# The attention loop of a small language-model tower, with the values product a head behind in 64-query halves and a staged projection

**Profile.** One profiled execution on the slowest core, in us unless ns is written; L12 is line 12 of the kernel. 1 busy time (PEld: TensorE's weight loads), 2 busy tenths in 40 slices (PEclk: granted clock), 3 DMA queues, 4 the chain that ended last, 5 costly groups with the idle time before them and its releaser, 6 DMA issues.

```text
span 719.5 us, 13139 instructions
## 1 busy us (share of the span) xinstructions
PE 666.7 (93%) x4615; PEld 578.9 (80%) x4615; DVE 347.6 (48%) x918; ACT 298.4 (41%) x528; POOL 142.3 (20%) x189
## 2 busy tenths in 40 slices
PE   3787999999999999999997899999985999999997
PEld 2665888888888888888885788988774889899997
DVE  3645666666666666664165822212248824222222
ACT  2372454545454545443333334444311544433331
POOL 9416111111111111130001711112102200112110
PEclk9897999999999999999999899999996899999999
DMA  5140222222222223220000001021000000110010
GB/s 188 38 88 5 46 48 44 47 44 47 44 47 44 47 44 86 60 44 15 1 1 1 1 30 30 29 58 30 30 30 1 0 1 1 30 59 29 29 45 29
DMA packets 24128, 26.86 MB, mean 37 GB/s; under 512 B 5321, under 2 KB 18385, under 8 KB 24050
## 3 DMA queue, kind: packets, MB, share of 16 engines
q0 software_dynamic: 3840, 12.59, 8.5%
q1 hardware_dynamic: 20260, 13.90, 6.5%
HBM read 12.84 MB, written 1.05 MB: 19 GB/s over the span
## 4 chain that ended last, share of the span: by engine, by line
PE 85%; DVE 9%; ACT 2%; issue 1%; POOL 1%; DMA 0%; SPq 0%; DVEq 0%; ACTq 0%; POOLq 0%
PE bank L1190 18%; PE bank L1326 17%; PE bank L1093 7%; PE bank L1095 6%; PE bank L1094 6%; PE bank L1150 6%; PE bank L1171 6%; PE bank L1172 5%; PE bank L1465 4%; PE bank L1174 1%; PE bank L1152 1%; DVE ln L790 1%; DVE stats L779 1%; PE bank L1275 1%; PE bank L1087 1%
## 5 line engine op out<-in xcount | busy, mean ns | idle before, releaser
L1326 PEld LDWEIGHTS bank<-w,arena 128*128 128x128 f32 (+1 forms) x1088 | 136.1, 187 | 18.2 <-DVE arena L970 4.8
L1326 PE MATMUL bank<-w,arena 128*128 128x128 f32 (+1 forms) x1088 | 145.6, 279 | 4.9 <-DVE arena L970 4.1
L666 ACT ACTIVATE arena<-bank 128x512 f32<-128x512 f32 x192 | 92.2, 490 | 128.7 <-PE bank L1174 88.3
L1190 PE MATMUL bank<-arena 128*128 128x96 f32 x1152 | 144.9, 276 | 0.4 <-ACT arena L666 0.4
L1190 PEld LDWEIGHTS bank<-arena 128*128 128x128 f32 x1152 | 140.6, 193 | 4.2 <-issue 0.5
L829 DVE TENSOR_REDUCE max_part<-bank 128x1 f32<-128x512 f32 (+3 forms) x128 | 73.6, 588 | 33.8 <-PE bank L1150 18.6
L715 ACT ACTIVATE arena<-bank,b 128x512 f32<-128x512 f32 (+2 forms) x96 | 51.6, 545 | 72.9 <-PE bank L1095 72.8
L1150 PE MATMUL bank<-arena_r 128*128 128x512 f32 (+1 forms) x192 | 77.0, 412 | 3.7 <-DVE max_part L829 3.0
L1171 PE MATMUL bank<-arena_r 128*128 128x512 f32 x192 | 78.4, 408 | 1.8 <-DVE arena_r L841 1.4
L970 DVE SCALAR_TENSOR_TENSOR arena<-bank,wsel_f,arena 128x128 f32<-128x128 f32 (+1 forms) x72 | 25.0, 349 | 89.0 <-PE bank L1326 88.6
L1172 PE MATMUL bank<-arena_r 128*128 128x512 f32 x192 | 67.1, 350 | 0.0
(11 more groups left out here) (202 smaller groups left out, 1116.5 us busy)
## 6 DMA issues: line engine op xcount, KB each, us to landing
arena_r<-k_high_up POOLq DMA_DIRECT2D x32, 256.0 KB, 4.0
arena_r<-arena_r POOLq DMA_DIRECT2D x16, 256.0 KB, 2.9
w<-in_w_f SPq DMA_DIRECT2D x16, 256.0 KB, 2.8
w<-in_w_g SPq DMA_DIRECT2D x16, 256.0 KB, 2.8
inverse<-in_inverse SPq DMA_DIRECT2D x1, 896.0 KB
fwd_pair<-in_fwd_pair SPq DMA_DIRECT2D x1, 768.0 KB
w_head<-in_w_qk SPq DMA_DIRECT2D x8, 64.0 KB, 1.7
hidden<-h SPq DMA_DIRECT2D x1, 512.0 KB, 3.2
```

The lines of the kernel that those rows point to most:

```text
L666: act.activation(p_t[:, s_first[c]:s_first[c] + width], st[c % 2][:, before:before + width], ACT.Exp, scale=DK ** -0.5).then_inc(probs_rea ...
L1190: mm = pe.matmul(pv[half][:, VW * (j % 4):VW * (j % 4 + 1)], p_t[:, at:at + P], v_head[b][:, i, :], start=(i == 0), stop=(i == j))
L1326: mm = pe.matmul(bank[2 + k % RING[layer]][0:rows, 0:D], hid[:, c, P * t:P * t + rows], w2[i][:, c, :], start=(c == 0), stop=(c == FC - 1))
```

**Old kernel.**

| what | value |
|---|---|
| time, median of 3 | 720.51 us (720.22 to 721.89) |
| span of the profiled execution | 719.5 us |
| TensorE matmul busy | 666.7 us, 93% |
| VectorE, ScalarE, GpSimd busy | 347.6, 298.4, 142.3 us |
| chain of waits: values product (L1190) | 18% of the span |
| the loop in the trace | about 60 to 351 us |
| TensorE idle from 95 to 360 us | 1.7 us, in five waits |
| granted TensorE clock from 95 to 345 us | 1.00 |
| f32r matmul of 384 columns behind another, start to next start (219.34 to 219.52) | 0.18 us |
| bf16 mask, start to next start (219.52 to 219.56) | 0.04 us |
| f32r matmul of 384 columns behind a mask (219.56 to 219.82) | 0.26 us |

**Reference program.**

```python
qkv = x @ W_in + b_in                      # 8 heads of 64
q, k, v = jnp.split(qkv.reshape(B, L, H, 3 * Dk), 3, axis=-1)
attn = jnp.einsum('bihd,bjhd->bijh', q, k) * scale
attn = attn * mask - NEG * (1.0 - mask)    # causal
attn = jax.nn.softmax(attn, axis=2)
res = jnp.einsum('bijh,bjhd->bihd', attn, v)
return res.reshape(B, L, H * Dk) @ W_out + b_out + x
```

**Modification.** The loop is unrolled. The values product of a head stands in the pass behind the one that makes its exponentials, so that these have two buffers. Each of its blocks becomes two matmuls, with 64 queries as weight and 66 columns streaming, that write the two partition halves of the same bank. The mask matmul of the scores with keys on the partitions is gone; GpSimd sets the masked exponentials to zero. The mask of the row maxima stays on TensorE. Queries and keys are evicted together, 128 partitions at a time, into one staging tile for the high and one for the low parts, and SyncE copies these to their places with six DMAs a head, of which row scores wait for four and the scores for the other two. The row maxima are transposed in two halves.

```diff
-VW = 96
-MAX_AT = 64
-MAX_END = MAX_AT + TB
+VW = 66
+MAX_AT = (64, 96)
+QT = 4
+HEADS = B * H
...
-        v_all = part(0, NT, H * DK)
-        o_all = part(8192, NT, H * DK)
-        p_t = part(16384, s_first[NS])
-        v_head = [part(20992 + 768 * i, TB, VW) for i in range(2)]
+        p_t = [part(4608 * i, s_first[NS]) for i in range(2)]
+        v_all = part(9216, NT, H // 2, 2 * VW)
+        mask_w = part(17664, HALF)
+        mask_b = part(18176, P // 2).bitcast(BF16)
+        ident_b = part(18304, P // 2).bitcast(BF16)
...
+            def move_parts(n):
+                b = n % B
+                low, high = slice(0, DK), slice(DK, P)
+                sp.wait_ge(qk_hi_ready, 2 * n + 2)
+                if n >= B:
+                    sp.wait_ge(scores_done, (n - B) * NS + NS)
+                sp.dma_start(query_hh[b][low, :].bitcast(F32), qk_hi[low, :].bitcast(F32)).then_inc(rows_moved[b], 16)
+                sp.dma_start(query_hh[b][high, :].bitcast(F32), qk_hi[low, :].bitcast(F32)).then_inc(rows_moved[b], 16)
+                sp.dma_start(key_hl[b][low, :].bitcast(F32), qk_hi[high, :].bitcast(F32)).then_inc(rows_moved[b], 16)
+                sp.dma_start(key_h1[b][low, :].bitcast(F32), qk_hi[high, :].bitcast(F32)).then_inc(scores_moved[b], 16)
+                sp.wait_ge(qk_lo_ready, 2 * n + 2)
+                sp.dma_start(key_hl[b][high, :].bitcast(F32), qk_lo[high, :].bitcast(F32)).then_inc(rows_moved[b], 16)
+                sp.dma_start(query_lm[b][low, :].bitcast(F32), qk_lo[low, :].bitcast(F32)).then_inc(scores_moved[b], 16)
+            def load_head(hd):
+                sp.wait_ge(w_head_split, hd * 2)
+                sp.dma_start(w_head[:], a["w_qk"][hd]).then_inc(w_head_loaded, 16)
+            for n in range(HEADS):
+                if n % B == 0 and n // B + 1 < H:
+                    load_head(n // B + 1)
+                move_parts(n)
...
+            no_share = pool.to_reg(0.0)
+            def mask_probs(n, diagonal):
+                for c in diagonal:
+                    block = p_t[n % 2][:, s_first[c]:s_first[c] + P]
+                    pool.wait_ge(probs_ready, n * NS + c + 1)
+                    pool.affine_select(block, block, pattern=[[1, P]], compare_op=ALU.is_ge, fill=no_share, base=0, channel_multiplier=-1).then_inc(probs_masked, 1)
+            def next_head(n):
+                if n // B + 1 < H:
+                    pool.wait_ge(qk_done, n * 2 + 2)
+                    split_head(hd=n // B + 1)
+            next_head(1)
+            for n in range(HEADS):
+                mask_probs(n, range(0, QT))
+                if n % B == 1:
+                    next_head(n + 2)
+                mask_probs(n, range(NS - QT, NS))
...
+                act.copy(v_all[:, t, :, 2:2 + 2 * DK], bank[v_bank(t)].rearrange("p (h d) -> p h d", d=2 * DK)).then_inc(v_ready, 1)
+            def high_parts(n, c):
                 cols = slice(HALF * c, HALF * (c + 1))
                 act.wait_ge(qk_done, n * 2 + c + 1)
...
+                if n and c == 0:
+                    act.wait_ge(rows_moved[(n - 1) % B], ((n - 1) // B + 1) * 64)
+                    act.wait_ge(scores_moved[(n - 1) % B], ((n - 1) // B + 1) * 32)
+                act.activation(qk_hi[:, cols], pj[c][:], ACT.Identity, bias=b_heads[:, n // B:n // B + 1]).then_inc(qk_hi_ready, 1)
+            def exp_head(n):
                 for c, (half, i, first, width) in enumerate(s_chunks):
...
+                    if c == 0 and n >= 2:
+                        act.wait_ge(pv_done, n - 1)
                     act.wait_ge(scores_done, n * NS + c + 1)
                     before = max(FAST - width, 0)
...
+                    act.activation(p_t[n % 2][:, s_first[c]:s_first[c] + width], st[c % 2][:, before:before + width], ACT.Exp, scale=DK ** -0.5).then_inc(probs_ready, 1)
+                    if c < 2 and n + 2 < HEADS:
+                        high_parts(n + 2, c)
...
+            def low_parts(n, c):
+                cols = slice(HALF * c, HALF * (c + 1))
+                dve.wait_ge(qk_hi_ready, n * 2 + c + 1)
+                if n and c == 0:
+                    dve.wait_ge(rows_moved[(n - 1) % B], ((n - 1) // B + 1) * 64)
+                    dve.wait_ge(scores_moved[(n - 1) % B], ((n - 1) // B + 1) * 32)
+                dve.scalar_tensor_tensor(out=qk_lo[:, cols], in0=pj[c][:], scalar=b_heads[:, n // B:n // B + 1], in1=qk_hi[:, cols], op0=ALU.add, op1=ALU.subtract).then_inc(qk_lo_ready, 1)
...
+                        to = max_part[:, 2 * (j - QT) + c:2 * (j - QT) + c + 1]
+                    dve.tensor_reduce(to, sm[m % 2][:, 0:width], AX.X, ALU.max).then_inc(rows_used, 1)
+                if end == NM:
+                    dve.wait_ge(rows_used, n * NM + NM)
+                    pairs = max_part[:].rearrange("p (j c) -> p j c", c=2)
+                    dve.tensor_tensor(max_cols[1][:, MAX_AT[1]:MAX_AT[1] + QT].unsqueeze(2), pairs[:, :, 0:1], pairs[:, :, 1:2], ALU.max).then_inc(max_ready, 1)
+            def max_rows(n, half):
+                at = slice(MAX_AT[half], MAX_AT[half] + QT)
+                dve.wait_ge(max_turned[half], n + 1)
+                to = query_lm[n % B][at, HALF * half:HALF * (half + 1)].rearrange("p (t q) -> p t q", q=P)
+                diagonal = ident[at, at].unsqueeze(2).broadcast_to([QT, QT, P])
+                dve.tensor_tensor(to, (pj[0], sm[0])[half][at, 0:P].unsqueeze(1).broadcast_to([QT, QT, P]), diagonal, ALU.mult).then_inc(max_row_ready[half], 1)
+            def divide(n, half):
+                hd, b = n // B, n % B
+                dve.wait_ge(pv_done, n + 1)
+                got = pv[half][:, 0:QT * VW].rearrange("p (t w) -> p t w", w=VW)
+                scale = o_scale[:, QT * half:QT * half + QT].unsqueeze(2)
+                odd = hd % 2
+                den_at, at = odd * DK, 2 - 2 * odd
+                dve.reciprocal(scale, got[:, :, den_at:den_at + 1]).then_inc(den_ready, 1)
+                dve.wait_ge(den_ready, 2 * n + half + 1)
+                to = v_all[:, b * TB + QT * half:b * TB + QT * half + QT, hd // 2, 2 + odd * DK:2 + odd * DK + DK]
+                dve.tensor_tensor(to, got[:, :, at:at + DK], scale.broadcast_to([P, QT, DK]), ALU.mult).then_inc(o_ready, 1)
+            def vector_step(n):
+                if n + 1 < HEADS:
+                    maxima(n + 1, 0, 1)
+                if n >= 2:
+                    divide(n - 2, 1)
+                if n + 1 < HEADS:
+                    maxima(n + 1, 1, 2)
+                if n + 2 < HEADS:
+                    low_parts(n + 2, 0)
+                if n + 1 < HEADS:
+                    maxima(n + 1, 2, 3)
+                if n + 2 < HEADS:
+                    low_parts(n + 2, 1)
+                if n + 1 < HEADS:
+                    maxima(n + 1, 3, 6)
+                    max_rows(n + 1, 0)
+                    maxima(n + 1, 6, NM)
+                if n >= 1:
+                    divide(n - 1, 0)
+                if n + 1 < HEADS:
+                    max_rows(n + 1, 1)
...
+            def project(n, c):
+                if n:
+                    pe.wait_ge(qk_lo_ready, n * 2 + c - 1)
+                if n >= 2 and c == 0:
+                    pe.wait_ge(max_row_ready[0], n - 1)
+                if n >= 2 and n % B == 0 and c == 0:
+                    pe.wait_ge(w_head_split, n + 2)
+                x = slice(n % B * L + HALF * c, n % B * L + HALF * (c + 1))
                 product3(pj[c][:], (w_head_hi[:], w_head_lo[:]), (ln_hi[:, x], ln_lo[:, x])).then_inc(qk_done, 1)
...
+            def score_rows(n, m):
+                b = n % B
                 j, c, width = m_chunks[m]
                 if m == 0:
...
+                    pe.wait_ge(rows_moved[b], (n // B + 1) * 64)
+                if m == 0 and n:
+                    pe.wait_ge(max_row_ready[1], n)
+                if m == 1 and n or m >= 2:
                     pe.wait_ge(rows_used, n * NM + m - 1)
...
+                cols = max(width, FAST)
                 on_diag = P * j < HALF * c + width and P * j >= HALF * c
...
+                mm = pe.matmul(sm[m % 2][:, 0:cols], query_hh[b][:, P * j:P * (j + 1)], key_hl[b][:, HALF * c:HALF * c + cols], start=True, stop=not on_diag)
                 if on_diag:
...
+                    mm = pe.matmul(sm[m % 2][:, width - P:width], ident_b, mask_b, start=False, stop=True)
                 mm.then_inc(rows_done, 1)
...
+            def turn_maxima(n, half):
+                if half == 0:
+                    pe.wait_ge(rows_used, n * NM + QT)
+                    pe.wait_ge(qk_lo_ready, min(n + 1, HEADS - 1) * 2 + 2)
+                else:
+                    pe.wait_ge(max_ready, n + 1)
+                end = MAX_AT[half] + QT
+                pe.transpose((pj[0], sm[0])[half][0:end, 0:P], max_cols[half][:], ident[:]).then_inc(max_turned[half], 1)
+            def scores(n, c):
+                b = n % B
                 half, i, first, width = s_chunks[c]
                 if c == 0:
...
```

(241 more changed lines are left out.)

152 lines of the change are left out of this document (23 added, 129 removed).

**After the run.** Change in run time: +8.4%.

The kernel became slower: 781.14 us median (780.42 to 783.22) against 721.13 us beside it, a ratio of 1.084 (95% interval 1.082 to 1.087). The forecast was 726 us, with a range of 688 to 752.

What follows compares the result with a forecast made beforehand. TensorE bounded the loop, but with its work cut to 13.4 us the copy ring would set passes of about 19.5 us for some 13 passes: a loop of about 297 us against 291, hence 726 us, range 688 to 752.

Steps and rivals of the forecast that it cites:

- this ring: Loop: copies for head n+2 wait for head n's last score, next pass's row scores for them; a pass about 19.5 us.
- TensorE bounds the loop: Loop: TensorE hardly waits in an 18.2 us pass; its work falls to about 13.4 us, alone giving some 645 us.
- The values product: 36 blocks a pass, 7.9 us: a block falls from 220 to some 115 ns, 3.8 us a pass.
- the one other place with 64-column weights: It starts a record pair every 110 ns with 128 columns streaming; about 57 ns expected with 66 in the values product.
- The eight masks: Mask matmuls removed: each worth 0.04 us and 0.08 us by which the next matmul is longer; 1 us together.
- The ring's copies: Row scores need the first five of six copies, in order: 1.6 + 5 x 1.3, given as about 7.5 us.
- From row scores to last score: From the row scores to the next head's last score TensorE has some 11.8 us of work, plus small VectorE waits.
- Long waits may also lower the clock: TensorE's waits, nearly 5 us a pass, may lower the granted clock and push the time up; no size given.
- The strongest way to the other side: On SyncE's queue copies overlap or reach 300 GB/s and more: ring shrinks to 17 us, time about 692 us.

**Why the forecast had the direction right and the size wrong.**

The main cause of the 60 us: the copies of a head's queries and keys wait until the last score of the head two before has been made, and the first row scores of the next pass wait for them. Copying (8.3 us from first issue to row scores) and computing (14.6 us from row scores to the next first issue) follow each other, and make a pass of 22.97 us, the mean of 13, where it was 18.2. With a third buffer for the two tiles that the row scores read, and the four copies for them ahead of the other two, the kernel took 694.0 us instead of 781.1; with the order of the copies alone it took 756.7.

The forecast named this ring and made its pass 19.5 us long. The length is the step that failed, in three of its terms: TensorE's work, the copying, and the lower clock, which stood in the sum at nothing.

- *TensorE bounds the loop, and its work in a pass falls by 4.8 us, from 18.2 to 13.4.* It fell by half of that: with the third buffer, at a clock of 1.00, TensorE was busy for 15.8 us of a pass. The values product held nearly: a block costs 128 ns where I said 115, and 220 before. Put back alone on the kernel with three buffers, whole blocks cost 54.9 us. The rule from the one other place with 64-column weights carried over, within 11%. The Trainium skill, "TensorE: Matmul & The Clock Gate", "Part 3: Packing small matmuls — row/col tiling", says that matmuls with few output rows run at the same time when they go to distinct column groups; the trace agrees: the two halves start 7 ns apart, and a block costs 128 ns in halves and 217 ns whole. The eight masks, to which I gave 1 us, brought nothing: the scores with keys on the partitions took 5.7 us in a pass without them and 5.5 with them. Why they did was not tried.
- *The copies become a ring.* Right, and the reason for the sign: 74.8 us of waits of TensorE on them in 14 passes, none with the third buffer.
- *The ring's copies take 7.5 us.* Measured 8.2 us, 8.3 in the mean. The sum was added wrongly: 1.6 + 5 x 1.3 is 8.1. Moving one copy out of the way brought 1.3 us in a pass, as 256 KB at 200 GB/s should; SyncE's queue was no faster than GpSimd's had been.
- *From row scores to last score TensorE has 11.8 us of work.* This is the 13.4 us less eight blocks and one projection, and it failed with them. With the wait filled by useless matmuls, so that the clock stayed at 1.00, the stretch took 13.2 us: 12.8 of work and 0.4 of waits for ScalarE.
- *Long waits may also lower the clock.* I named it and gave it no price, though it was a consequence of the wait of nearly 5 us that I forecast myself (5.3 us in the mean; 19.5 less 13.4 would have made it 6). Behind the true waits the stretch took 14.6 us in the mean, 1.5 more than with the wait filled, and the granted clock averaged 0.60 and 0.78 over the first 7.6 us of the two passes that were cut into windows. Filled, the kernel took 20.2 us less.

That pass by the same sum: 8.3 + 12.8 + 0.4 + 1.5 = 23.0 us, against 7.5 + 11.8 + 0.2 = 19.5. Of the 3.5 us between them 1.5 is the clock, 1.0 the work, 0.8 the copies. Over 13 passes that is 45 us, most of the 55 us between forecast and result.

The sign was in part luck: 726 us lies 0.8% above the kernel before, with a chance of 0.49 for slower and 0.43 for faster. The errors in the terms all went the same way, and made a near draw a loss of 8.4%.

The strongest way to the other side, copies that overlap or move at 300 GB/s and more, did not come: the DMA engines were busy in every slice of the copying, at 164 to 303 GB/s in slices of 0.65 us, eight of eleven between 195 and 240.

**What to carry to other kernels.**

When a stage is made shorter, look for the buffer whose release starts a transfer, and sum the circle from release to transfer to first reader to release: with two buffers and a reader that runs a head ahead, it has no slack, and it can be longer than the stage ever was. Price a forecast wait of TensorE twice, once as the wait and once as the lower clock behind it. Count a mask, or any short matmul, as saved only when the pass has shown it: here eight of them went, and the scores took no less time. Where weights of fp32 matmuls are used once, halves of 64 columns written to the two partition halves cost 128 ns where the whole block cost 217; with the ring out of the way that was worth 54.9 us. What it is worth inside the ring was not run.

**What the runs showed of the hardware that was not expected.**

- Behind waits of 5.1 us TensorE's granted clock fell, to a mean of 0.60 over 7.6 us of nearly full work in one pass and 0.78 in the next, and came back to 1.00. With waits of 3.8 to 4.7 us, in the kernel with the row scores' copies first, the first row score took 0.58 us in seven passes and 0.38 to 0.46 us in the other seven, while in the change as it was made it took 0.51 to 0.58 us behind all 14 waits. Twenty matmuls of 512 columns in the wait, leaving 0.62 us of it, kept it at 1.00.
- Copies of 64 partitions by 4 KB within the on-chip memory ran at about 200 GB/s from either queue, three or six in a row. What sets that rate was not tried.
- Whole fp32 blocks with weights of 128 columns took 217 ns with 66 columns streaming and 220 ns with 96.
